# First output stage of a two-layer kernel: the last block's factors, the projections and the products with the patterns in another order

### Which function is being tuned?

```python
# attn: (B, H=8, T, 64), the weighted values of the first attention
rms = jnp.sqrt(jnp.mean(attn * attn, axis=-1, keepdims=True))
attn = gamma * (attn / (rms + EPS)) * (1.0 - LAMBDA_INIT)
y = attn.transpose(0, 2, 1, 3).reshape(B, T, 2 * H * D) @ Wout
x = _layernorm(x + y)
input_acts = gelu(jnp.einsum('bsd,nd->bsn', x, input_patterns))   # 1024 patterns
input_acts_seq = input_acts.mean(axis=1)                           # then the top 128 of them
```

### What was edited?

In the stage's function alone: the inverse for the last block stands behind the first block's norm, and its spreading and norm lie within the second block's groups of patterns. The second block's projection and turning are done ahead of the first block's patterns; the third block's projection is done head by head between the second block's groups, and its result is turned behind the sixth of them; the last block's projection follows the second block's groups. The layer norm is split in two parts (begin, finish), and bank 5 is free once begin has taken it. TensorE gets 14 products at the start of the stage and 10 ahead of the first turned x, whose results nobody reads, and ScalarE gets one Gelu of one column ahead of the patterns. The removed order of TensorE's work is left out here; it stands in the kernel above.

```diff
...
-            def finish(b):
+            def begin(b):
                 x = M.x[:, TPB * b:TPB * (b + 1), :]
 
                 dve.wait_ge(y, b + 1)
-                link(nc.vector.tensor_tensor(x, x, PS[:, 5, :].rearrange("p (t d) -> p t d", d=D), ALU.add))
+                nc.vector.tensor_tensor(x, x, PS[:, 5, :].rearrange("p (t d) -> p t d", d=D), ALU.add).then_inc(y_taken, 1)
+                dve.wait_ge(y_taken, b + 1)
...
+
+            def finish(b):
...
             cut_rest(0)
             stack_parts(0)
             norm(0)
+            invert_last()
             norm(1)
-            for b in range(B):
-                finish(b)
-                if 1 <= b and b + 1 < B:
-                    norm(b + 1)
-                if b == 1:
-                    cut_rest(1)
-                low(b)
-                if b == 0:
-                    invert_last()
-                if b == 1:
-                    stack_parts(1)
+            begin(0)
+            finish(0)
+            begin(1)
+            low(0)
+            finish(1)
+            norm(2)
+            cut_rest(1)
+            low(1)
+            stack_parts(1)
+            norm(3)
+            begin(2)
+            finish(2)
+            low(2)
+            begin(3)
+            finish(3)
+            low(3)
...
             take_yT(0)
+
+            nc.scalar.activation(M.s2[:, 0:1], M.eps[:], ACT.Gelu)
+            high(1)
+            take_yT(1)
             for b in range(B):
-                if b + 1 < B:
-                    take_yT(b + 1)
+                if b == 2:
+                    take_yT(3)
                 act.wait_ge(x1T, b + 1)
                 nc.scalar.activation(M.x16[:, 0, b * S:(b + 1) * S], PS[:, 7, :], ACT.Copy).then_inc(x_hi, 1)
                 if b == 1:
                     middle(1)
...
+                    if b == 1 and n == 4:
+                        take_yT(2)
...
-                if b == 0:
-                    high(1)
...
-            def project(b):
-
-                if b >= 1:
-
+            def project(b, h):
+                if h == 0 and b >= 1:
                     pe.wait_ge(yT_c, b)
-                for h in range(HP):
-                    pe.wait_ge(normed, HP * b + h + 1)
-                    mm = pe.matmul(PS[:, 6, :], M.Wout[:, h, :], M.o[:, h, b * S:(b + 1) * S],
-                                   start=(h == 0), stop=(h == HP - 1))
-                mm.then_inc(yT, 1)
+                pe.wait_ge(normed, HP * b + h + 1)
+                mm = pe.matmul(PS[:, 6, :], M.Wout[:, h, :], M.o[:, h, b * S:(b + 1) * S],
+                               start=(h == 0), stop=(h == HP - 1))
+                if h == HP - 1:
+                    mm.then_inc(yT, 1)
 
             def turn_y(b):
                 pe.wait_ge(yT_c, b + 1)
                 if b >= 1:
-
-                    pe.wait_ge(x1, b)
+                    pe.wait_ge(y_taken, b)
                 for t in range(TPB):
...
+            def turn_x(b):
                 pe.wait_ge(x1, b + 1)
                 if b >= 1:
                     pe.wait_ge(x_lo, b)
                 for t in range(TPB):
                     mm = pe.transpose(PS[:, 7, t * P:(t + 1) * P], M.x[:, TPB * b + t, :], M.ident[:])
                 mm.then_inc(x1T, 1)
+
+            def pattern(b, n):
+                i = b * NTI + n
+                xh, xl = (M.x16[:, k, b * S:(b + 1) * S] for k in range(2))
+                ph, pl = (M.pat16[:, k, n * P:(n + 1) * P] for k in range(2))
+                if i >= 2:
+                    pe.wait_ge(gelu, i - 1)
+                if n == 0:
+                    pe.wait_ge(x_hi, b + 1)
+                pe.matmul(PS[:, i % 2, :], ph, xh, start=True, stop=False)
+                pe.matmul(PS[:, i % 2, :], pl, xh, start=False, stop=False)
+                if n == 0:
+                    pe.wait_ge(x_lo, b + 1)
+                pe.matmul(PS[:, i % 2, :], ph, xl, start=False, stop=True).then_inc(acts, 1)
+
+            def warm(n):
+
+                for _ in range(n):
+                    pe.matmul(PS[:, 7, :], M.pat16[:, 0, 0:P], M.pat16[:, 1, 0:S], start=True, stop=True)
+
+            warm(14)
+            pe.wait_ge(stacked, 1)
+            spread_factors(0)
+
+            pe.wait_ge(sq, 1)
+            for h in range(HP):
+                mm = pe.matmul(PS[32 * h:32 * h + 32, 4, :], M.blk[:, 32 * (B - 1):32 * B], M.sqb[B - 1][:, h, :],
+                               start=True, stop=True, skip_group_check=True)
+            mm.then_inc(ms, 1)
+            for h in range(HP):
+                project(0, h)
+            spread_factors(1, 0, 2)
+            turn_y(0)
+            spread_factors(1, 2)
+            for h in range(HP):
+                project(1, h)
+            spread_factors(2, 0, 2)
+            turn_y(1)
+            warm(10)
+            turn_x(0)
+            for n in range(NTI):
+                pattern(0, n)
+                if n == 5:
+                    spread_factors(2, 2, 3)
+                if n == 6:
+                    spread_factors(2, 3)
+            turn_x(1)
+            for n in range(NTI):
+                pattern(1, n)
+                if n < HP:
+                    project(2, n)
+                if n == 1:
+                    pe.wait_ge(stacked, 2)
+                    spread_factors(3, 0, 2)
+                if n == 3:
+                    spread_factors(3, 2, 3)
+                if n == 4:
+                    spread_factors(3, 3)
+                if n == 5:
+                    turn_y(2)
+            for h in range(HP):
+                project(3, h)
+            turn_x(2)
+            for n in range(NTI):
+                pattern(2, n)
+                if n == 0:
+                    turn_y(3)
+            pe.wait_ge(x_lo, 3)
+            turn_x(3)
+            for n in range(NTI):
+                pattern(3, n)
             pe.wait_ge(M.ffn_in, 16 * M.n_ffn)
 
 
```

More of the change, by code:

```diff
@@ L967, in l0_output @@
         rest = sem("rest")
+        y_taken = sem("y_taken")
         stacked = sem("stacked")
@@ L1007, in invert_last, with norm @@
                 dve.wait_ge(inv, 1)
-            def norm(b):
-                for h in range(HP):
+            def norm(b, first=0, last=HP):
+                for h in range(first, last):
                     o = M.o[:, h, b * S:(b + 1) * S]
@@ L1130, in turn_y @@
                 mm.then_inc(y, 1)
+            def turn_x(b):
+                pe.wait_ge(x1, b + 1)
+                if b >= 1:
+                    pe.wait_ge(x_lo, b)
+                for t in range(TPB):
+                    mm = pe.transpose(PS[:, 7, t * P:(t + 1) * P], M.x[:, TPB * b + t, :], M.ident[:])
+                mm.then_inc(x1T, 1)
+            def pattern(b, n):
[15 more added lines that the diff above has]
+            warm(14)
             pe.wait_ge(stacked, 1)
@@ L1139, in _ @@
             mm.then_inc(ms, 1)
-            project(0)
+            for h in range(HP):
+                project(0, h)
             spread_factors(1, 0, 2)
             turn_y(0)
[L1143 to L1173, removed]
```

### Where does the old version spend its time?

The page is one execution under the profiler, slowest core; times in us unless marked ns, Lnnn a source line. Parts: engine busy times, 40 slices in busy tenths (PEclk is TensorE's granted clock), DMA queues, the critical chain, the costliest instruction groups (busy, mean ns, idle before and its releaser), DMA issues. The chain is left out here.

```text
span 888.5 us, 14729 instructions
## 1 busy us (share of the span) xinstructions
PE 735.6 (83%) x5002; PEld 345.3 (39%) x5002; DVE 761.0 (86%) x1493; ACT 667.9 (75%) x1417; POOL 179.0 (20%) x206
## 2 busy tenths in 40 slices
PE   6789989988987778822368899999989999999995
PEld 2333333333333233311233211111247666766664
DVE  5999999999999857487766999999658899999986
ACT  3898999899999525623146889898868878878884
POOL 0000000000000000000008809000014554545463
PEclk9799999899999878956569999999999999999998
DMA  4111111111130050071001001000000000000000
GB/s 159 44 64 37 36 59 49 37 36 54 54 120 26 2 152 0 1 251 35 0 8 64 1 2 37 5 34 1 2 1 1 2 2 14 1 1 13 2 14 13
DMA packets 34091, 31.92 MB, mean 36 GB/s; under 512 B 4897, under 2 KB 29729, under 8 KB 34017
## 3 DMA queue, kind: packets, MB, share of 16 engines
q1 hardware_dynamic: 33872, 30.85, 10.7%
q10 hardware_dynamic: 144, 0.13, 0.1%
HBM read 14.13 MB, written 1.05 MB: 17 GB/s over the span
## 5 line engine op out<-in xcount | busy, mean ns | idle before, releaser
L373 DVE TENSOR_REDUCE neg_max<-PS 128x2 f32<-128x1024 f32 x128 | 155.8, 1218 | 4.7 <-PE PS L231 4.6
L892 DVE TENSOR_REDUCE neg_max<-PS 128x2 f32<-128x1024 f32 x128 | 149.5, 1220 | 8.2 <-PE PS L687 7.0
L1761 POOL CAST exp_ring<-exp_ring 128x512 f16<-128x512 f32 x144 | 115.9, 806 | 188.5 <-ACT exp_ring L1740 188.3
L832 ACT ACTIVATE exp_ring<-PS 128x512 f32<-128x512 f32 x256 | 137.4, 601 | 18.5 <-PE PS L727 18.3
L1854 DVE TENSOR_TENSOR exp_ring<-exp_ring 128x512 f16<-128x512 f32 x144 | 105.6, 750 | 12.5 <-POOL exp_ring L1761 5.0
L1681 PE MATMUL PS<-w_high,exp_ring 128*128 128x128 f16 x576 | 103.9, 219 | 13.2 <-DVE exp_ring L1854 12.4
L1735 ACT ACTIVATE exp_ring<-PS 128x512 f32<-128x512 f32 x144 | 85.8, 596 | 32.3 <-PE PS L1669 27.8
L240 PE MATMUL PS<-ident,exp_ring 128*128 128x128 f32 x512 | 85.0, 291 | 25.0 <-ACT turned L315 24.5
L1684 PE MATMUL PS<-w_high,exp_ring 128*128 128x128 f16 x576 | 103.7, 219 | 0.0
L1683 PE MATMUL PS<-w_low,exp_ring 128*128 128x128 f16 x576 | 103.7, 219 | 0.0
L305 ACT ACTIVATE exp_ring<-PS,neg_max 128x512 f32<-128x512 f32 x128 | 90.8, 709 | 13.2 <-DVE neg_max L373 11.3
(11 more groups left out here) (302 smaller groups left out, 1329.5 us busy)
## 6 DMA issues: line engine op xcount, KB each, us to landing
q_stack<-qk_parts SPq DMA_DIRECT2D x57, 128.0 KB, 2.3
k_stack<-qk_parts SPq DMA_DIRECT2D x57, 128.0 KB, 2.3
qk_parts<-in_piwT SPq DMA_DIRECT2D x1, 2048.0 KB, 9.2
w_stage<-in_fcT SPq DMA_DIRECT2D x8, 256.0 KB, 4.5
w_stage<-in_prT SPq DMA_DIRECT2D x8, 256.0 KB, 3.8
x_transposed<-in_xT SPq DMA_DIRECT2D x4, 256.0 KB, 5.4
V<-in_patT SPq DMA_DIRECT2D x1, 512.0 KB, 5.1
spread<-in_spread SPq DMA_DIRECT2D x1, 512.0 KB, 5.7
```

The lines of the kernel that those rows point to most:

```text
L373: nc.vector.tensor_reduce(M.nm0[:, n % 4, :], PS[:, bank:bank + 2, :], AX.X, ALU.max, negate=True)\
L832: nc.scalar.activation(M.Pr[:, n % RING, :], PS[:, 4 + n % 3, :], ACT.Exp, scale=A.scale).then_inc(exp_done, 1)
L892: nc.vector.tensor_reduce(cols, PS[:, bank:bank + 2, :], AX.X, ALU.max, negate=True).then_inc(freed, 1)
L1761: nc.gpsimd.tensor_copy(M.hh[n % A.Q], M.sq[n % A.SB]).then_inc(hi_done, 1)
```

### What were the times without the change?

| what | before |
|---|---|
| median of 3 runs | 891.44 us (888.31 to 892.95) |
| the profiled execution, its own time | 890.38 us |
| the profiled execution, its span | 888.5 us |
| PE busy | 735.6 us, 83% of the span |
| DVE busy | 761.0 us, 86% |
| ACT busy | 667.9 us, 75% |
| mean granted clock of TensorE | 0.927 of full speed |
| the stage that is changed | about 309.6 to 377 us of the span |

### What was predicted before the run?

The stage was taken as a serial chain with no engine full. First Gelu at 332.1 instead of 333.19 and distances summing to 32.4 against 38.20 made about 6.9 us less: 884.5 us, range 881.0 to 888.5.

### Faster or slower?

New time over old: 0.9934, so faster.

The changed kernel took 884.92 us (median of 20 runs, 882.78 to 891.87) against 891.42 us before (20 runs, 888.31 to 893.87). The ratio is 0.9934, with a 95% interval of 0.9917 to 0.9951: 5.9 us less, between 4.4 and 7.4. The profiled execution of after took 882.78 us, with a span of 880.8 us.

The account below looks back on a forecast made before the run.

Parts of the forecast that it names:

- The stage as a serial chain: Nothing behind the stage starts before its last Gelu, so what the stage gains or loses moves the end by as much.
- no engine is full within the stage: Within the stage no engine is full; the chain passes from TensorE to ScalarE to VectorE at each block.
- The four terms: First Gelu at 332.1 instead of 333.19; distances between blocks' first Gelus 8.3, 15.8, 8.3 instead of 17.54, 12.82, 7.84 us.
- the largest term: First to second block's first Gelu: a clean turn with two spreadings, about 8.3 us instead of 17.54.
- the start's gain: Ahead of the first Gelu: full clock worth about 2 us on the squares and first projection, partly taken back.
- The later term: Second to third block's first Gelu: 7.84 plus third projection 3.4, fourth 3.5, about 1 us of waits: 15.8 instead of 12.82.
- The clock: At the stage's start, 14 idle products keep TensorE busy, so the stretch granted 0.59 runs at full clock; about 2 us.
- the early table load: Ahead of the first Gelu, on ScalarE: said to help, with no size of its own given.
- The strongest way to the other side: Granted clock stays at half despite idle products: about 898 us; slower by over 0.5% was given 0.04.

### Why was the prediction right on the time, and wrong on the main cause?

The main cause of the gain, as the traces show it, is the place of one inverse on VectorE; the second cause are 24 idle products (products whose results nobody reads), which hold TensorE's clock. These two make the whole gain: with both of them and nothing else of the new order, the kernel before had a stage of 54.10 us, against 54.26 for the whole change and 61.67 before, and its ratio to before was 0.9934, the same as that of the whole change.

In the kernel before, the last block's inverse (an addition of 0.68 us and a reciprocal of 3.35 us) stood between the first and the second block's layer norms, on the chain that TensorE and ScalarE waited for. With the inverse alone moved behind the first norm, where VectorE had been waiting for TensorE, the stage was 6.18 us shorter, 55.49 us; with it put back into the changed kernel, 5.52 of the 7.41 us that the stage had gained were lost.

Not all of the 6.18 us is the inverse's own time. From the first block's low half to the third norm VectorE took 9.97 us before and 5.85 with the inverse moved: 4.12 us. Another 1.44 are the third projection's time, at a clock that no longer fell ahead of it (5.04 us against 3.60). And 0.70 lie ahead of the first Gelu: there TensorE waited 2.76 us before and 2.70 with the inverse moved, and the clock fell to 0.50 in the first trace alone; no run shows that this hangs on the inverse. With idle products in both and the clock at 1.00, moving the inverse took 3.33 us off the stage, from 57.43 to 54.10.

Point by point:

- The stage as a serial chain whose gain moves the end by as much: right. The stage became 7.41 us shorter in the two traces, and 517.1 and 517.3 us followed it. The time fell by 6.5 us between the medians, and by 5.9 (4.4 to 7.4) by the ratio.
- That no engine is full within the stage: wrong where it mattered. In the window from 332 to 344 us of the kernel before, VectorE was busy for 11.34 of 12 us, 4 of them with the inverse; the forecast took only the clock from that window.
- The sizes: 884.5 us was forecast and 884.92 measured. The four terms were all near: 1.1 us less ahead of the first Gelu (1.46 in the traces), and distances between the blocks' first Gelus of 8.3, 15.8 and 8.3 us (8.05, 15.86 and 8.34).
- The step that failed is the reason given for the largest term. The distance from the first block's first Gelu to the second's was to fall from 17.54 to 8.3 us "since the projection, the norm and the half clock" leave it. The inverse was counted only as a cost that takes part of the start's gain back, not as 4 us that leave the chain between the first two blocks. And the projection's leaving is no gain: with the third projection put whole ahead of the second block's patterns instead of head by head between them, that distance grew by 3.30 us and the next shrank by 3.34. The later term held the same projection again. The 8.3 us were added up from what would be left, a turn and two spreadings, and that came true because the inverse had gone; that the sum held without naming it is in part luck.
- The clock: the idle products hold it, as forecast; it was 1.00 throughout the stage, where it had been 0.59 and 0.78 in two windows. About 2 us were forecast for the start. Without the idle products the changed kernel's stage was 2.55 us longer, 1.41 of them ahead of the first Gelu and 1.13 in the distance to the second block's; put into the kernel before, idle products brought its first Gelu 2.87 us forward. "TensorE: Matmul & The Clock Gate" of the Trainium skill, section "What's actually happening", says that the array's clock has two states, 1.2 and 2.4 GHz, and that activity releases the lower one; the traces agree: in the kernel before the granted clock was 0.50 from 329.8 to 336.0 us and 1.00 right behind it, and the third projection took 5.04 us at a mean of 0.71 where the same work took 3.60 at full clock.
- Clock and inverse are not two separate prices. Idle products alone (the 24 and 14 more in the wait ahead of the third projection) took 4.24 us off the stage of the kernel before, the inverse alone 6.18, and 24 idle products with the inverse 7.57 instead of 10.42. Each of the two alone already brought the third projection, and the turning of the first block's x, to full clock, and that can be gained only once. With the inverse moved, TensorE waited 0.15 us instead of 2.47 ahead of that projection, and it ran at full clock without idle products. And at full clock the moved inverse no longer fits into VectorE's wait: the first Gelu came 0.78 us later with it.
- The rest of the new order (the second projection done early, the third woven in, the split layer norm, the early table load) brought nothing that the traces show: 54.26 us with it and 54.10 without.
- The early table load (one Gelu of one column, so that ScalarE has its table ahead of the patterns) "helps" by next to nothing. With the load at its old place but the clock at full and the inverse moved, the first Gelu began within 0.15 us of the end of the product it needed. "ScalarE: Activation LUTs" of the Trainium skill, section "What ACT_TABLE_LOAD costs", gives about 1283 ns for the load; the trace agrees, 1.28 us, but almost all of it ran while VectorE and TensorE made the product ready.
- The strongest way to the other side, a clock that stays at half in spite of the idle products, did not come.

What stays open: each stage was read from one trace, and the clock's falls may lie elsewhere in other executions. The whole times bear out that idle products and inverse together give the gain, but not how it is shared between them: with the inverse put back, the changed kernel was still 4.7 us (1.9 to 7.7) faster than before, though its stage was only 1.89 us shorter; with the inverse alone moved it was 4.5 us (1.2 to 7.9) faster. These two ran on another chip than the runs with idle products in the kernel before, and no run shows whether the difference between stage and time is real.

### What carries over to other kernels?

When a stretch is to become shorter, list what stands in it on the engine that the others wait for, in order: a long operation whose result is needed only much later (here 4 us for the last block's factors) is the first thing to move into that engine's own wait. Count work that is only shifted from one turn to the next as zero until the engine that does it is shown to be free in the new place. A wait removed ahead of TensorE may pay twice, since the clock then doesn't fall for the work behind it (here 2.47 us of waiting became 0.15, and the projection behind it took 3.60 us instead of 5.04); so idle products and a removed wait must not be summed as if they were independent.

### What did the runs show of the hardware that was not expected?

The clock does not fall by the length of the last wait alone. In the kernel before TensorE waited 2.76 us for the first block's x, and the clock was 0.50 from 329.8 to 336.0 us. With the inverse alone moved it waited 2.70 us at the same place, and the clock was 1.00 in the windows from 326 to 344 us. In the changed kernel without idle products it waited only 1.36 us there, and then twice 0.69, and the clock was 0.53 from 335.6 to 339.2 us. What decided between them stays open. The three waits, in this order:

```profile
329.88 1.11 PE L1152 MATMUL PS<-ident,x_tokens 128*128 128x128 f32 x4 [2.76 <-DVE x_tokens L1037]
```

```profile
332.82 0.66 PE L1151 MATMUL PS<-ident,x_tokens 128*128 128x128 f32 x4 [2.70 <-DVE x_tokens L1037]
```

```profile
333.00 0.66 PE L1149 MATMUL PS<-ident,x_tokens 128*128 128x128 f32 x4 [1.36 <-DVE x_tokens L1041]
```

And the clock of a later stage that no change touched went with differences in whole executions as large as the change: one profile (the kernel before with idle products and the inverse moved) had 6 us more behind the stage than after, with a granted clock of 0.72 in 30 us where the other seven had 0.89 to 0.94. Among the 20 runs of after, those at a mean clock of 0.933 took 882.8 to 884.1 us, and those at 0.920 or less took 891.4 to 891.9. The span of one execution does not rank two such kernels; the stage in the trace shows where they differ, though it too is that of one execution.
